# Head parts stored with four heads side by side, and a stack side loaded by three DMAs instead of three or six

**Profiler page.** The page is one execution under the profiler, slowest core; times in us unless marked ns, Lnnn a source line. Parts: engine busy times, 40 slices in busy tenths (PEclk is TensorE's granted clock), DMA queues, the critical chain, the costliest instruction groups (busy, mean ns, idle before and its releaser), DMA issues. The chain is left out here.

```text
span 4559.0 us, 57265 instructions
## 1 busy us (share of the span) xinstructions
PE 3661.8 (80%) x21548; PEld 1735.9 (38%) x21549; DVE 2159.1 (47%) x3645; ACT 2384.0 (52%) x3645; POOL 397.1 (9%) x286
## 2 busy tenths in 40 slices
PE   4878878888888788887887888788876574389889
PEld 1223333333333333333433333333333232266556
DVE  5432566356536653665366535653554652022222
ACT  1879744874487458745874587458742042011111
POOL 1000000000000000000000000000000001522222
PEclk8999999999899999999999999999998697699999
DMA  5434224422442244224412541244121213011111
GB/s 124 96 81 82 60 48 107 97 57 49 109 98 54 51 108 97 53 53 107 105 44 59 110 98 43 63 107 96 43 42 38 56 29 120 22 47 43 40 41 39
DMA packets 187122, 321.03 MB, mean 70 GB/s; under 512 B 30222, under 2 KB 64143, under 8 KB 185632
## 3 DMA queue, kind: packets, MB, share of 16 engines
q1 hardware_dynamic: 176128, 291.47, 28.9%
q0 software_dynamic: 10752, 26.26, 1.9%
HBM read 216.03 MB, written 102.17 MB: 70 GB/s over the span
## 5 line engine op out<-in xcount | busy, mean ns | idle before, releaser
L842 ACT ACTIVATE prob<-slot 128x1024 f32<-128x1024 f32 (+2 forms) x1280 | 1183.9, 939 | 1240.3 <-PE slot L742 772.5
L853 ACT ACTIVATE slot<-slot 128x1024 f32<-128x1024 f32 x1024 | 1045.9, 1022 | 79.4 <-PE slot L750 79.4
L738 PE MATMUL slot<-turned 99*128 99x512 bf16 (+6 forms) x3072 | 795.2, 335 | 198.4 <-DVE maxes L1092 59.6
L1092 DVE TENSOR_REDUCE maxes<-slot 128x1 f32<-128x768 f32 (+7 forms) x768 | 704.2, 955 | 322.9 <-PE slot L767 319.6
L750 PE MATMUL slot<-plain 96*128 96x512 bf16 x2048 | 615.7, 392 | 128.1 <-ACT slot L853 71.5
L782 PE MATMUL o_bank<-prob,vs 128*17 128x512 f32 (+3 forms) x6144 | 677.8, 515 | 21.6 <-ACT o_sb L864 11.1
L764 PE MATMUL slot<-turned 96*128 96x512 bf16 (+3 forms) x1536 | 424.0, 356 | 211.6 <-DMA turned<-head_parts 134.7
L738 PEld LDWEIGHTS slot<-turned 96*128 96x128 bf16 (+1 forms) x3072 | 278.7, 100 | 647.9 <-issue 160.5
L742 PE MATMUL slot<-mask_sb,idb 128*128 128x128 bf16 x2048 | 399.6, 223 | 0.0
L884 POOL TENSOR_TENSOR tmp<-tmp,table_sb 128x1024 f32<-128x1024 f32 x64 | 156.4, 2444 | 2411.0 <-ACT tmp L825 1397.8
L764 PEld LDWEIGHTS slot<-turned 96*128 96x128 bf16 x1536 | 132.1, 104 | 500.2 <-DVE maxes L1092 160.5
(11 more groups left out here) (143 smaller groups left out, 3407.2 us busy)
## 6 DMA issues: line engine op xcount, KB each, us to landing
head_parts<-parts SPq DMA_DIRECT2D x288, 256.0 KB
turned<-head_parts SPq DMA_DIRECT2D x448, 128.0 KB, 8.3
plain<-head_parts SPq DMA_DIRECT2D x224, 128.0 KB, 6.7
turned<-head_parts SPq DMA_DIRECT2D x64, 384.0 KB, 6.2
turned<-head_parts SPq DMA_DIRECT2D x64, 256.0 KB, 6.8
plain<-head_parts SPq DMA_DIRECT2D x32, 384.0 KB, 4.5
xs<-in_x SPq DMA_DIRECT2D x10, 1024.0 KB, 16.1
plain<-head_parts SPq DMA_DIRECT2D x32, 256.0 KB, 5.3
```

The costliest lines, as they stand in the source:

```text
L738: last = nc.tensor.matmul(dst, head(turned, g % 2, 1, j, rows_)[:, kb * P:(kb + 1) * P], head(turned, g % 2, 0, j, rows_)[:, lo:lo + w], s ...
L842: nc.scalar.activation(dst.rearrange("p (h n) -> p h n", h=heads)[:, :, 0:w], slot[:].rearrange("p (h n) -> p h n", h=heads)[:, :, 0:w], A ...
L853: nc.scalar.activation(slot[:], slot[:], ACT.Exp, scale=SCALE, accum_out=sums[:, qb, h:h + 1]).then_inc(drained(item), 1)
L1092: nc.vector.reduce_max(maxes[:].rearrange("p (j t) -> p j t", t=TT)[:, j:j + heads, qb], slot[:].rearrange("p (h n) -> p h n", h=heads)[:, ...
```

**Starting point.**

| | before |
|---|---|
| time, median of 3 runs | 4553.45 us |
| profiled execution: time, span | 4560.83 us, 4559.0 us |
| TensorE matmul busy | 3661.8 us (80%) |
| ScalarE busy | 2384.0 us (52%) |
| VectorE busy | 2159.1 us (47%) |
| GpSimd busy | 397.1 us (9%) |
| mean granted TensorE clock | 0.926 |
| DMA | 321.03 MB, mean 70 GB/s, 187122 packets |

**Reference program.**

```python
x = x + attn(layernorm(x))         # first attention
x = x + ffn(layernorm(x))          # second attention (latent keys), then a mixture of 4 experts

# first attention: the numerator from rotated q and k, the denominator from plain ones
num = exp(q_rot @ k_rot.T / 4)
den = sum(exp(q @ k.T / 4), -1)    # over all keys, without the causal mask
y   = where(causal, num / den, 0) @ v
out = y @ w_out.T + b_out

# second attention: q from x, k and v from a normalised latent of 128 channels
out = softmax(where(causal, rope(q) @ rope(k).T / 4, -inf)) @ v @ Wo.T
```

**Modification.** The tensor in DRAM gets its dimensions in another order, so that for one part and one channel the rows of 1024 tokens of all heads follow each other. Four heads of one part and channel are then one piece of 8 KB. Side 0 of a stack is loaded as parts 0 to 2, 0 to 1 and 0, as before. Side 1 is loaded as part 0 three times over by one DMA with a repeated source, part 1 twice, and part 2 once: three DMAs where there were six. The store of a part writes the same rows of 2 KB to other places. The counts that the waits use are changed to match (12 for a group of the first attention and 6 for one of the second, in place of 18 and 9).

```diff
-                count[x[2] % 2] += 18 if x[1] == 0 else 9
+                count[x[2] % 2] += 4 * PARTS if x[1] == 0 else 2 * PARTS
...
-    scratch = nc.dram_tensor("head_parts", (6, HEADS, PARTS, HD, T), BF16, kind="Internal").ap()
+    scratch = nc.dram_tensor("head_parts", (6, PARTS, HD, HEADS, T), BF16, kind="Internal").ap()
...
                         h0 = GROUP * g
                         at = 0
-                        for term in ([[0, 1, 2], [0, 1], [0]] if side == 0 else [[0], [0], [0], [1], [1], [2]]):
-                            n = len(term) * HD
-                            src = scratch[row, h0:h0 + GROUP, term[0]:term[-1] + 1].rearrange("h t d n -> (t d) h n")
-                            sp.dma_start(dst[at:at + n, :].rearrange("p (h n) -> p h n", h=GROUP),
-                                         src).then_inc(stack_in[par], 16)
+                        for k in range(PARTS):
+                            n = (PARTS - k) * HD
+
+                            if side == 0:
+                                src = scratch[row, 0:PARTS - k, :, h0:h0 + GROUP].rearrange("t d h n -> (t d) (h n)")
+                            else:
+                                src = scratch[row, k, :, h0:h0 + GROUP].rearrange("d h n -> d (h n)")
+                                src = src.unsqueeze(0).to_broadcast([PARTS - k, HD, GROUP * T])
+                            sp.dma_start(dst[at:at + n, :], src).then_inc(stack_in[par], 16)
                             at += n
...
-                                sp.dma_start(scratch[row, 8 * blk:8 * blk + 8, t],
+                                sp.dma_start(scratch[row, t, :, 8 * blk:8 * blk + 8].rearrange("d h n -> h d n"),
                                              parts[:, job % 2, t, :]).then_inc(parts_out[job % 2], 16)
```

**Effect.** Change in run time: +10.1%.

The changed kernel takes 5023.1 us, median of 4 runs (5014.46 to 5033.12), beside 4555.25 us for the kernel before (median of 4 runs). The ratio on record is 1.101, with a 95% interval of 1.099 to 1.103 (the two medians alone give 1.103): 10% slower, where 2% faster was forecast.

A forecast was written before the change was run, and what follows sets the result against it. The prediction took TensorE to bound the kernel where the change acts. From 4553 us it took 105 for stack waits and 5 for scores, and added 10 for waits on VectorE's maxima: about 4453 us, range 4395 to 4535.

The forecast's parts named there:

- the time of a stack's load: Second attention: 7 to 8 us from first issue to last landing, in place of about 12, so 4 to 5 us sooner.
- Where the wait would fall: Second attention, before the maxima: TensorE's 134.7 us in 25 waits for stacks; the first attention's loads hide.
- VectorE's waits: Stores of parts keep their 2 KB pieces and count, so VectorE's 93.5 us of waits for them stay.
- The gain of 105 us from pieces of 8 KB: Second attention's stack loads: about 4.2 us off each of TensorE's 25 waits, 105 us.
- the rate of weight loads with rows of 8 KB: Stack loads: at the weight loads' 354 GB/s, 1.5 MB takes 4.5 us instead of 6.9.
- The issue: Stack loads: six DMAs in place of nine, issued in 2.7 us, about 6/9 of 4.09.
- The way to a slower kernel that was named: Stores scattered at 32 KB, 16-row loads spreading poorly: VectorE's 93.5 us doubles, loads stay slow, 4640 us; slower: chance 0.05.

**Why the prediction was wrong.**

**The main cause: the loads with a repeated source ran on 3 and 2 of the 16 DMA engines.** The step that failed is the time of a stack's load. The prediction took all six loads of a stack to spread over 16 engines, and forecast 7 to 8 us to the last landing in place of about 12. In the changed kernel the source of side 1's largest load is three copies of 16 rows, and of the next two copies, with the copies as the outermost dimension. For 11 us of one load the engines' busy share was 0.16, standing at 0.19 (3 of 16) and then at 0.12 (2 of 16), and the first matmul that needs the load came 19.1 us after its first issue, where the kernel before took 11.3. With the channels as the outermost dimension instead, and all else of the change kept, the kernel took 4556.8 us, 0.25% under the kernel before, in place of 5023.1. In a third kernel side 1 was loaded by six DMAs of 16 rows, with nothing repeated, and the two large loads of side 0 had a source with a leading 3 and 2: it took 5125.0 us. So a few engines are enough for the loss, and the repeat itself isn't needed. The Trainium skill states this rule ("DMA: Bandwidth & Descriptors", section "Why a DMA increments its semaphore by 16 and not by 1"): the number of engines is the largest up to 16 that divides the outermost dimensions of both sides. By that rule 48 rows from a source of 3 by 16 get 3 engines and 32 rows from 2 by 16 get 2. The trace agrees: packets under 512 B fell from 30222 to 23022, by 7200. The 288 DMAs that went away account for 4608, one on each of 16 engines, and the other 2592 are exactly 96 x 13 + 96 x 14, for 96 stacks with 13 engines unused in one load and 14 in another.

**The two loads shared their few engines.** They ran on the same ones, or the share would have stood at 5 of 16 (0.31), which it did not: 384 KB over 3 and 256 KB over 2 are 128 KB each, and with a sixteenth of the rest (56 KB) the fullest engine has 312 KB of a stack's 1.5 MB, where an even split gives 96 KB. This is an estimate from the sizes; what is measured is the 19.1 us in place of 11.3.

**Where the wait would fall was read rightly.** The prediction placed it in the second attention, where TensorE waits for a stack before it computes the row maxima. That wait went from 134.7 to 352.1 us, while a stretch of the first attention took 114 us before and after. What the prediction left out is what else stands behind a slow load on the same queue; it left VectorE's waits as they were and said nothing of the clock. TensorE's wait for an addition to `xs`, which follows a load of x, went from 6.4 to 103.8 us, and VectorE's wait for the stores of parts from 93.5 to 234.4 us; with channels outermost they are 8.7 and 87.8 us. The granted clock fell from 0.926 to 0.881 on average: while TensorE waited 12.7 us for one stack it went from 1.00 to 0.50, that is from 2.4 to 1.2 GHz, and TensorE's busy time grew by 69.5 us for the same matmuls.

**The gain of 105 us from pieces of 8 KB doesn't exist either.** The prediction took the rate of weight loads with rows of 8 KB, 354 GB/s, for the stacks, and 229 GB/s as the stack's rate before. But the window of those 229 GB/s also holds a load of x behind the stack, which writes 128 partitions in rows of 1 KB. In the kernel before, the issue of that load, then a stretch with the stack alone and one with x alone:

```profile
1041.45 0.39 SPq L493 DMA_DIRECT2D plain<-in_x  x1
```

```profile
1041.00:1045.00 4.00, 2.06 (x19) 0.74 (x16) 0.00 (x0) 2.90 (x4) 0.00 (x0) 1.00 1.07 205
1047.00:1049.00 2.00, 1.48 (x16) 0.66 (x16) 1.04 (x2) 0.00 (x0) 0.00 (x0) 0.78 1.09 379
```

The stack's pieces of 2 KB drained at 205 GB/s, and the shorter rows of x at 379: the length of a piece was not what held the stack back. With the new layout but six DMAs of 16 rows for side 1 (six plain loads), so 16 engines for every load, the kernel took 4570.4 us, ratio 1.0003 (0.9992 to 1.0013): pieces four times as long are worth nothing here. With channels outermost, so with 16 engines and pieces of 8 KB, a stack drained at 193 GB/s with the queues full. In the kernel before, with 2 KB, the same stack drained at 204 GB/s:

```profile
1084.00:1089.00 5.00, 3.82 (x34) 2.37 (x32) 2.48 (x8) 3.71 (x6) 0.00 (x0) 1.00 1.06 204
```

The loads of weights and of x write 128 partitions per DMA, and the stack's loads 16 to 48. With one load of 96 partitions per side in place of three, same rows and bytes (both kernels take 96 different rows for each side, so that the scores are other numbers), the rate was 247 GB/s in place of 206, and the kernel took 4465.9 us in place of 4536.6. Fewer DMAs alone gave less elsewhere: from six plain loads for side 1 to channels outermost 288 DMAs went away and the engines' mean busy time on the queue fell by 22 us, and here 384 went away and it fell by 183 us. But 247 is still far from 354; what makes up the rest (the source, whose rows lie 32 KB apart, or each row being read twice for a stack) stays open. The Trainium skill gives a rule that bears on it ("SBUF — State Buffer", section "Door 1: The DMA port swizzle (why `[64,N]` ≈ `[32,N]`)"): the rate of a DMA depends on how many of the 16 ports of SBUF its partitions reach, and partitions 0 to 63 reach only 8 of them, 64 to 127 the other 8. The trace agrees in direction, with 193 to 206 GB/s for loads of at most 48 partitions, 247 for 96 and 379 for 128; which ports were busy no run here shows.

**The issue was a little dearer than forecast.** Six issues were forecast at 2.7 us, two thirds of the 4.09 us of nine. In most stacks of the changed kernel they took 3.2 us, in some over 4; why some take longer stays open.

**The way to a slower kernel that was named was not the one that came.** It put 4640 us on stores to scattered places, which would double VectorE's 93.5 us of waits, and on loads of 16 rows that give few, long pieces to spread (its terms add up to 4647). The stores' new places cost nothing: with six plain loads for side 1 these waits were 79.9 us. Loads of 16 rows in pieces of 8 KB cost nothing either, in the same run. Trouble with spreading there was, but in the loads of 48 and 32 rows, from the order of the source's dimensions, and the loss was five times as large.

**What to carry to other kernels.**

Before a DMA with a repeated or split source, look at the outermost dimension of both sides: a leading 3 or 2 ran on 3 or 2 engines here, and exchanging it with the 16 behind it was worth 10% of the kernel's time. When a transfer is slow while the DMA share is low, compare the share with small multiples of a sixteenth, and compare the counts of small packets. Take a transfer's rate from one that writes as many partitions, not from one with pieces as long, and look that nothing else drains in the window: here one DMA over 96 partitions beat three over 48, 32 and 16 by 1.6%.

**What the runs showed of the hardware that was not expected.**

- The engines that the loads use can be read from the count of packets under 512 B: 30222, 23022, 25614 and 27630 in the kernel before, the changed one, the one with channels outermost and the one with side 0's parts kept apart. The differences are exactly one packet per engine and DMA.
- With full queues, loads of 16 to 48 partitions drained at 193 to 206 GB/s and loads of 96 at 247 GB/s, with the same 16 engines and pieces of 8 KB (one stack of each kernel). A load of x over 128 partitions in rows of 1 KB drained at 379 GB/s.
- Reading each row once per side, where it had been up to three times per side, with as many reads and different rows in a stack, moved the ratio from 0.9975 to 0.9931, each against the kernel before on its own chip.
- A load confined to few engines holds up other transfers of its queue: the median from issue to landing of the 1 MB loads of x rose from 16.1 to 31.4 us, and was 16.8 with channels outermost.
